# Loading x and the first weight in pieces, and running the first norm, transposes and products tile by tile

## The diff under test

x comes in two loads (tile 0, then tiles 1 and 2) and the source weight in two (columns 0 to 511, then 512 to 1023), each with a semaphore of its own, ordered x tile 0, weight half 0, x tiles 1 and 2, weight half 1, and all ahead of the edge lists and small rows. VectorE norms tile by tile. TensorE waits for the second GpSimd step (the identity) instead of for all constants; it transposes tile 0, makes the product of tile 0's first half, transposes tile 1, makes the second half, transposes tile 2, and goes on with the products of tiles 1 and 2. ScalarE copies tile 0 ahead of the square root of tile 1, and tiles 1 and 2 after the evacuations of tile 0's halves. Two waits are moved to semaphores that exist already, with the counts that belong to them.

```diff
         def _(sp):
-            sp.dma_start(x3, xin.rearrange(tiles, p=P)).then_inc(S("x_loaded"), 16)
+            ww = a["L0_Ww"].rearrange("(c p) n -> p c n", p=P)
+            sp.dma_start(x3[:, 0], xin[0:P, :]).then_inc(S("x_loaded0"), 16)
+            sp.dma_start(Ww[:, 0:4, 0:D], ww[:, 0:4, 0:D]).then_inc(S("Ww_loaded_src0"), 16)
+            sp.dma_start(x3[:, 1:NT], xin[P:N, :].rearrange(tiles, p=P)).then_inc(S("x_loaded1"), 16)
+            sp.dma_start(Ww[:, 0:4, D:2 * D], ww[:, 0:4, D:2 * D]).then_inc(S("Ww_loaded_src1"), 16)
             sp.dma_start(src_i, srcd.rearrange("(p t) -> p t", p=P)).then_inc(S("edges_loaded"), 16)
             sp.dma_start(dst_i, dstd.rearrange("(p t) -> p t", p=P)).then_inc(S("edges_loaded"), 16)
-            ww = a["L0_Ww"].rearrange("(c p) n -> p c n", p=P)
             for row, name in ((war, "L0_Wa"), (bar, "L0_ba")):
                 sp.dma_start(row, a[name].partition_broadcast(P)).then_inc(S("rows0_loaded"), 16)
-            sp.dma_start(Ww[:, 0:4, :], ww[:, 0:4, :]).then_inc(S("Ww_loaded_src"), 16)
             sp.dma_start(Ww[:, 4:8, :], ww[:, 4:8, :]).then_inc(S("Ww_loaded_dst"), 16)
...
-            pe.wait_ge(S("consts_ready"), 1)
-
-            for t in range(NT):
-                transposes("1", t).then_inc(S("xT_psum"), 1)
-            for t in range(NT):
-                if t == 0:
-                    pe.wait_ge(S("Ww_loaded_src"), 16)
+            pe.wait_ge(S("pool_step"), 2)
+            transposes("1", 0).then_inc(S("xT_psum"), 1)
+            for t in range(NT):
                 pe.wait_ge(S("xT_ready"), nth("1", t + 1))
                 for half in range(2):
                     if t:
                         pe.wait_ge(S("src_half_ready"), 2 * (t - 1) + half + 1)
+                    else:
+                        pe.wait_ge(S(f"Ww_loaded_src{half}"), 16)
                     project(t, 3 + half, xT, Ww[:, 0:4, D * half:D * half + D]).then_inc(S("src_rows_psum"), 1)
+                    if t == 0:
+                        transposes("1", half + 1).then_inc(S("xT_psum"), 1)
...
-            pe.wait_ge(S("weights_split"), 1)
+            pe.wait_ge(S("place_used"), 2)
...
-            row_roots()
-            for t in range(NT):
-                copy_T("1", t)
+            row_root(0)
+            copy_T("1", 0)
+            row_root(1)
+            row_root(2)
             for t in range(NT):
                 for half in range(2):
                     act_.wait_ge(S("src_rows_psum"), 2 * t + half + 1)
                     act_.activation(ab[t][:, D * half:D * half + D], pb[3 + half][:, :], ACT.Copy).then_inc(S("src_half_ready"), 1)
+                    if t == 0:
+                        copy_T("1", half + 1)
...
-            act_.wait_ge(S("shifter_in_ready"), 1)
+            act_.wait_ge(S("half_sc_ready"), 2)
...
-            dve.wait_ge(S("x_loaded"), 16)
-            layernorm(x3, xn3, "1")
+            for t in range(NT):
+                dve.wait_ge(S(f"x_loaded{min(t, 1)}"), 16)
+                tile_root(x3[:, t, :], t)
+                tile_norm(xn3, x3, t)
+            dve.wait_ge(S("xn_ready"), nth("1", NT))
...
-            stt(V_("nmr", 3), mv[:, :, 0], -1.0, rstd, ALU.mult, ALU.mult).then_inc(S("shifter_in_ready"), 1)
+            stt(V_("nmr", 3), mv[:, :, 0], -1.0, rstd, ALU.mult, ALU.mult).then_inc(S("half_sc_ready"), 1)
...
-            tt(tok_w4[:, :, :, 3], w_left, tok_w4[:, :, :, 2], ALU.subtract).then_inc(S("weights_split"), 1)
+            tt(tok_w4[:, :, :, 3], w_left, tok_w4[:, :, :, 2], ALU.subtract).then_inc(S("place_used"), 1)
```

## The computation

```python
def _layernorm(x, axis=-1, eps=1e-05):
    m = jnp.mean(x, axis=axis, keepdims=True)
    v = jnp.var(x, axis=axis, keepdims=True)
    return (x - m) / jnp.sqrt(v + eps)
...
# x: [384, 512], normalized before the layer; Ww: [1024, 1024], Wv: [512, 512]
out = (x @ Wv + bv).reshape(n, H, HD).transpose(1, 0, 2)
x1 = x[edges[0]]
x2 = x[edges[1]]
e = jnp.concatenate([x1, x2], axis=1) @ Ww + bw
e = e.reshape(-1, H, 2 * HD).transpose(1, 0, 2)
e = jax.nn.leaky_relu(e, 0.01)
w = (e @ Wa + ba)[..., 0]
mat = jnp.full((H, n, n), -jnp.inf, jnp.float32)
mat = mat.at[:, edges[0], edges[1]].set(w)
mat = jax.nn.softmax(mat, axis=-1)
...
```

## Where the time went without the edit

| | before |
|---|---|
| median of 3 runs | 830.37 us (829.98 to 833.03) |
| the profiled execution, own time | 826.04 us |
| its span in the trace | 824.3 us |
| TensorE matmul busy | 637.2 us, 77% of the span |
| VectorE busy | 507.3 us, 62% |
| ScalarE busy | 252.8 us, 31% |
| DMA, mean over the span | 252 GB/s, 208.07 MB |

### One profiled run, no edit

The page is one execution under the profiler, slowest core; times in us unless marked ns, Lnnn a source line. Parts: engine busy times, 40 slices in busy tenths (PEclk is TensorE's granted clock), DMA queues, the critical chain, the costliest instruction groups (busy, mean ns, idle before and its releaser), DMA issues.

```text
span 824.3 us, 9492 instructions
## 1 busy us (share of the span) xinstructions
PE 637.2 (77%) x2879; PEld 317.8 (39%) x2879; DVE 507.3 (62%) x1437; ACT 252.8 (31%) x1072; POOL 202.8 (25%) x223
## 2 busy tenths in 40 slices
PE   4972345533334938998989999889999999999966
PEld 2431112211113934455455545444444444444422
DVE  3377999889887997547473244774449644443512
ACT  2104776555662332345232010211111111211211
POOL 6047677777772000000000000011101101101100
PEclk9995556755555878999999999999999999999998
DMA  8688878787875709704000002378999999999981
GB/s 330 248 309 319 299 253 261 251 261 261 260 252 195 249 29 410 249 1 154 0 1 1 0 0 77 125 325 357 422 421 421 420 421 423 420 423 421 422 362 42
DMA packets 46645, 208.07 MB, mean 252 GB/s; under 512 B 7969, under 2 KB 12577, under 8 KB 37120
## 3 DMA queue, kind: packets, MB, share of 16 engines
q1 hardware_dynamic: 27296, 145.70, 43.7%
q0 software_dynamic: 19296, 61.75, 22.1%
HBM read 199.67 MB, written 10.31 MB: 255 GB/s over the span
## 4 chain that ended last, share of the span: by engine, by line
PE 60%; DMA 14%; DVE 13%; POOL 5%; issue 5%; ACT 2%; SPq 0%; POOLq 0%; DVEq 0%
PE bank L853 14%; PE bank L543 8%; PE bank L873 6%; PE bank L891 5%; DMA score<-late,e_i 4%; PE bank L741 4%; PE bank L756 4%; DVE R L1324 3%; PE bank L657 3%; POOL R L454 2%; PE bank L650 2%; DMA R<-L_w 2%; DMA R<-tok_tab,slot_tok 2%; DMA R<-tab_src,e_i 2%; POOL R L447 2%
## 5 line engine op out<-in xcount | busy, mean ns | idle before, releaser
L992 ACT ACTIVATE R<-R 128x128 f32<-128x128 f32 x384 | 113.0, 295 | 98.7 <-DVE R L1328 98.7
L591 PE MATMUL bank<-R 128*128 128x384 bf16 x144 | 50.5, 486 | 117.3 <-DVE R L1287 117.3
L853 PE MATMUL bank<-R 128*64 128x512 f32 (+1 forms) x432 | 107.2, 611 | 9.5 <-DMA R<-L_w 8.4
L496 POOL DMA_INDIRECT R<-tok_tab,slot_tok x33 | 33.0, 1000 | 248.7 <-DVE slot_f L1711 203.2
L1723 DVE TENSOR_TENSOR R<-R,bank 128x256 f32<-128x256 f32 x34 | 14.3, 421 | 109.0 <-ACT R L1105 109.0
L543 PE MATMUL bank<-R,late 128*128 128x512 f32 x168 | 77.4, 620 | 2.2 <-DMA R<-L_Ww 2.2
L992 ACT ACTIVATION_READ_ACCUMULATOR R<-R 128x1 f32 x384 | 71.6, 186 | 0.0
L591 PEld LDWEIGHTS bank<-R 128*128 128x128 bf16 x144 | 13.3, 119 | 149.9 <-DVE R L1287 140.9
L1324 DVE TENSOR_TENSOR R<-R 128x1032 f32<-128x1032 f32 x48 | 59.1, 1232 | 17.2 <-DMA R<-tab_src,e_i 10.5
L485 POOL MEMSET R<- 128x512 f32 x3 | 1.6, 525 | 242.4 <-DVEq L1642 242.3
L1328 DVE SCALAR_TENSOR_TENSOR R<-R,sm 128x1024 f32<-128x1024 f32 x48 | 59.1, 1231 | 1.7
(11 more groups left out here) (374 smaller groups left out, 1093.4 us busy)
## 6 DMA issues: line engine op xcount, KB each, us to landing
R<-L_w SPq DMA_DIRECT2D x54, 1536.0 KB, 15.1
late<-L_w SPq DMA_DIRECT2D x18, 1536.0 KB, 15.3
R<-L_w SPq DMA_DIRECT2D x2, 3072.0 KB, 15.4
score<-R POOLq DMA_DIRECT2D x9, 512.0 KB, 12.3
R<-L_Ww SPq DMA_DIRECT2D x2, 2048.0 KB, 13.9
R<-L_W SPq DMA_DIRECT2D x4, 1024.0 KB, 9.2
R<-score SPq DMA_DIRECT2D x2, 1536.0 KB, 10.9
tab_src<-R SPq DMA_DIRECT2D x3, 516.0 KB, 3.8
```

The lines of the kernel that those rows point to most:

```text
L496: pool.indirect_dma_start(out=xg[j], out_offset=None, in_=tok_tab[:, :], in_offset=bass.IndirectOffsetOnAxis(ap=slot_tok[:, i:i + 1], axis=0),
L591: last = pe.matmul(pb[s][:, 0:N], oh[:, e % 2, 0, P * s:P * s + P], oh[:, e % 2, 1, :], start=(e == 0), stop=(e == ET - 1))
L853: last = pe.matmul(pb[4 + i % 2][part, :], xeT[i % 2][:, k, part], w13[e % NWB][:, k, :], start=(k == 0), stop=(k == KD - 1), tile_positio ...
L992: act_.activation(own, own, ACT.Copy, accum_out=w_e3[:, t, h:h + 1]).then_inc(S("heads_summed"), 1)
```

## Measured

New time over old: 0.9918, so faster.

| | before | after |
|---|---|---|
| median | 831.91 us (6 runs, 829.98 to 834.86) | 824.54 us (6 runs, 824.01 to 827.78) |
| ratio to before, 95% interval | | 0.9918 (0.9892 to 0.9944) |
| the profiled execution, own time | 826.04 us | 824.01 us |
| its span | 824.3 us | 822.5 us |

The profiled execution of before was 4 us quicker than the quickest of its six timed runs. So the two spans, 1.8 us apart, are not the measure; the medians and the ratio are. The two traces are good for the start stage, and there they can be compared step by step.

The account below looks back on a forecast made before the run. TensorE's products were taken as the bound, everything later moving with the first product: 6.5 us sooner less 1.9 for transposes is 4.6, perhaps 5; 830.4 - 4.8 = 825.6 us, range 823.0 to 829.0.

Parts of the forecast that it names:

- The start: Start stage on TensorE: the first product moves from 14.55 us to 8.0 us, about 6.5 us sooner.
- the branch of the norm, transposes and copy: Before the first product: tile 0 landed at 4.2 us, norm 2.25, four transposes 0.94, copy 0.60, giving 8.0 us.
- The transposes between the products: On TensorE, transposes of tiles 1 and 2 now stand between products, giving back 2 x 0.94 = 1.9 us.
- The second weight half: Load of the source weight's second half: forecast to land at 11.9 us, just before it is wanted near 12.4.
- the rival forecast: Not faster: second weight half lands late behind the score fill, TensorE waits some 4 us, leaving 830; chance of same 0.36.

## Review

### Why the prediction held

The forecast was 825.6 us, 4.8 sooner; measured were 824.54 us with a ratio of 0.9918 (0.9892 to 0.9944) to before, 6.8 us, and in a second comparison 825.02 us with 0.9937 (0.9914 to 0.9960), 5.2 us. The main cause is the one forecast: the products on TensorE, for which everything later waits, end sooner, at 52.1 and 52.4 us in two traces instead of 56.0 and 56.5, and the rest of the kernel moves with them. The first gather then starts at 59.0 and 58.6 us instead of 62.1 and 62.7, the result of the edge loop is read back at 255.1 and 255.9 instead of 257.3 and 260.6, and from there to the end all four traces have 567.0 to 567.5 us. Three variants of the kernel after, run side by side, show the same: with dummy transposes ahead, with dummy products ahead, and with the loads of before, their products ended at 52.7, 55.6 and 59.4 us in a trace of each, and they took 823.07, 827.20 and 831.25 us. That is 8.2 us more time for 6.6 us of later products, the same within the scatter.

- **The start.** Forecast at 8.0 us instead of 14.55, by the branch of the norm, transposes and copy; measured 7.75, with the copy the last to come. Tile 0 of x landed at 3.6 us instead of the 4.2 estimated, and the first weight half at 6.5 (7.2 estimated), so that neither load is waited for by TensorE. Right.
- **Neither half of the change does it alone.** With the new order and the loads of before, the kernel was 0.34% slower than before (ratio 1.0034, 1.0007 to 1.0060): products' end 59.35 us. With the new loads and the order of before it took the time of before (0.9994, 0.9965 to 1.0022): all of x is complete at 8.0 us instead of 5.6, as half of the weight goes ahead of two of its tiles, and three norms and three groups of transposes follow before the first product at 13.98. The prediction added up both together and did not say that each needs the other.
- **The transposes between the products.** Forecast 1.9 us, measured 2 x 0.44 = 0.88. The price was read from transposes that ran at the lower pace of TensorE; where they stand now the engine is at its higher one.
- **A term that was missing: TensorE's pace at the start.** The first half of tile 0 takes 5.65 us where the same work takes 3.44 in the second half, 2.2 us lost. The first trace of before, from which the prediction was made, had 41.48 - 96 x 0.4294 = 0.26 us of this (96 products, 0.4294 us each at the quick pace), so 1.95 is new against it. The sum by these traces: 6.80 for the start, less 0.88 for transposes, less 1.95 is 3.97 us, and 56.03 - 52.07 = 3.96 is what they show. The forecast of 4.6 to 5 came close in part by luck, as two wrong sizes offset each other: 1.0 us too much for the transposes, 1.95 left out. Nor is the slow pace a price of the change in every execution: a second trace of the kernel before lost 2.14 us to it (its products took 43.36 us, 41.22 at the quick pace), with the weight landed 1.4 us sooner. Against that trace the sum is 5.43 for the start, less 0.88, less 0.07, which gives the 4.47 that lie between the two products' ends.
- **That the pace is the engine's** and not the weight's or the loads' is shown by five dummy products on the identity, put ahead: they ran slow in place of the first half (weight loads 0.86 us apart until 11.1 us, then 0.43), and the first half behind them took 3.43 us, with the same weight and the loads running on, at 422 GB/s against 329 in the slow stretch. The rows call the granted clock 1.00 all through; the times from one weight load to the next, 0.86 and 0.43 us, one twice the other, fit the lower and the higher of TensorE's two levels, 1.2 and 2.4 GHz. The Trainium skill, "TensorE: Matmul & The Clock Gate", Part 1, says "the default state is throttled, and activity releases the throttle"; the slow start and later quick pace agree, but 3.67 us of dummy transposes ahead brought the quick pace no sooner. By a caution of the same page, under "Seeing it yourself", the traces' records of that throttle were seen to be unreliable, and here too the granted clock does not show what the instructions do.
- **The second weight half** was feared to hold TensorE in the middle. It landed at 10.7 us and was wanted at 13.8: no wait. So the rival forecast, about 830 us by a wait of some 4 us in the middle, did not come.

What stays open is a part of the size. The traces give 3.6 to 4.5 us (two ends after against two before); the two ratios give 5.2 and 6.8. With the products held back to 55.6 us by dummy products, 0.4 to 0.9 sooner than before, the kernel still was 0.34% faster (0.9940 to 0.9992). That may be 1 to 3 us from elsewhere in the change, or the scatter: one and the same kernel before took 824.6 to 836.4 us in 32 runs. From the products' end to the end of the span, the traces of the two kernels show 768.3 and 771.4 us before, 770.4 and 771.0 after, and point to no such place. What differs between these traces lies almost wholly between the products' end and the read-back of the edge loop's result (201.3 and 204.1 us before, 203.0 and 203.5 after); so, in these traces, no stage behind the edge loop can have given it.

### What to carry to other kernels

A load that is split so that compute can start early pays only when the compute is also reordered to start on the first piece; each was tried alone here: the split loads gave nothing, and the new order cost 2 to 3 us. Moving work that used to lie inside a wait into a full stretch has a price, and the engine that now starts earlier may do its first work at half its pace: take the price of an instruction from a stretch at the pace that it will run at, not from the first instructions of the trace. When executions of one kernel differ by more than the gain looked for, compare the point at which the changed stage hands over, and not the spans.

### What the hardware showed that was not expected

- When TensorE's pace doubles varies from one execution of a kernel to the next: in two traces of before at about 15.0 and 17.0 us, in two of after at 11.9 and about 12.5. In the second trace of before this took back all of a weight that had landed 1.4 us sooner (products' end 56.54 against 56.03).
- Sixteen f32 dummy transposes from 1.6 to 5.3 us ahead of the true work did not bring the higher pace forward: the first half then took 6.39 us, and the pace changed near 13.3. What would have brought it forward wasn't tried.
